# Values of image tokens computed from staged image patches, with the value bias added to the residual by GpSimd

## The chip, the cores and the metric

The kernel runs on one core of a Trainium2 chip. The metric is device time in microseconds (us) of one execution. Inputs and outputs are float32. Matrix products that need float32 accuracy are made from float32 numbers split into a high and a low part in the `float32r` format ("hi" and "lo"): a product takes three matmuls (hi·hi, hi·lo, lo·hi).

## The reference

Eight images of 224x224 pixels are cut into 1024 patches of 7x7, each patch becomes a token of 256 numbers, 77 text tokens follow, and one transformer layer with two experts per image works on the 1101 tokens.

```python
h = einsum('bnd,ed->bne', patches, W) + b + pos          # 1024 image tokens
h = concatenate([h, txt], axis=1)                        # 1101 tokens
x = layernorm(h)                                         # (h - mean) / sqrt(var + eps)
q, k, v = x @ Wq.T + bq, x @ Wk.T + bk, x @ Wv.T + bv
mask = (q[:, :, 0] != 0) & (k[:, :, 0] != 0)
prob = where(mask, softmax(where(mask, q @ k.T / 16, -1e9)), 0)
h = h + (prob @ v) @ Wo.T + bo
h = h + ffn(layernorm(h))     # mean of tokens -> router -> 2 of 8 experts -> layernorm
```

## The kernel before

All 8 images of 9 token tiles (128 tokens each, the last has 77 text tokens) stay on the chip in `Z`, one slot of 256 numbers per partition and tile. The tiles of an image are worked on in 3 chunks (c) of 3 tiles (j). The kernel has a setup, a first pass for image 0, an attention phase of 24 bodies (one for each image b and chunk c), a router, and the FFN.

Setup folds the weights: `A` (from Wq and Wk) makes scores out of the layer norm's output directly, and `fold` holds Wv and Wo multiplied together, with 4 further columns: q and k of column 0 for the mask, and a term for the softmax shift. `WV_hi` and `WV_lo` are its split (L779, L780). `v_bias` is the bias row of those 260 columns.

The order of the work in a body is written out by hand for each engine, and every step waits on counting semaphores; each engine works its list in order. A body does attention for chunk (b, c) and, between it, prepares chunk c of the next image (b+1). What TensorE does in a body (L1293 to L1352), with the steps that the prediction speaks of:

- `turn_probs(b, c, 0)`, then `scores_of(b, c, 1)`, the three patch embeddings of the next image (`embed`, L1188) between the thirds of `attend(b, c, 0)`;
- `turn_probs(b, c, 1)`, `scores_of(b, c, 2)`, `turn_xn` (transposes of the next image's normalised tokens), `queries`, `attend(b, c, 1)`;
- `values(b+1, c, 0)` (L1200): V of one tile, 6 matmuls of 260 columns (`three`, 2 halves x 3) with the transposed tokens `xT_hi`, `xT_lo` as one operand and `WV_hi`, `WV_lo` as the other; `turn_probs(b, c, 2)`;
- `scores_of` of the next chunk's tile 0, `values(b+1, c, 1)`, `values(b+1, c, 2)`, `attend(b, c, 2)`.

`turn_probs` of a tile waits for that tile's exponentials (`exp_tile`, L601, on ScalarE), which wait for `shift` (L858) on VectorE, which waits for the scores. Before the next body's `turn_probs`, VectorE works off (L942 to L966): `finish(b, c, 1)` (L885: residual plus attention output, then moments), `value_sum` and `low_v` of tile 0, `PT_lo` of tile 2 in three parts (L933), `shift` of the next chunk's tile 0, `value_sum` and `low_v` of tiles 1 and 2, `finish(b, c, 2)`. `value_sum` (L827) adds the row `v_bias` to the product in PSUM; ScalarE copies it to `V_hi` (`split_v`, L589); `low_v` (L835) takes `V_lo` as the difference, and fills `q_zero`, `c_row` and `mask`.

GpSimd (L515 to L520) runs per body `ln1_and_bo(b+1, c)` (L479: reciprocal deviations `rs1`, for which VectorE's `normal1`, L812, waits; then `bo_row` added to three tiles of `Z`) and three times `ln2_sum` (L490: the second layer norm's statistics and a running sum of its output in `acc`, one slot per image). In the last body TensorE sums `acc` over the partitions for 7 images (`sum_tokens`, L1269, L1351).

The patches of an image lie, transposed and with their hi and lo parts stacked (98 partitions), in slots 4 to 7 of that image in `Z` until `add_tokens` (L789) writes the tokens there.

In the first pass image 0 goes through embedding, normalisation, transposes and values chunk by chunk with nothing beside it (TensorE L1277 to L1291, ScalarE L607 to L617, VectorE L901 to L923, GpSimd L509 to L513).

## Time and profile before

| | us |
|---|---|
| median of 3 runs | 1147.81 |
| lowest, highest | 1146.97, 1150.44 |
| the profiled execution | 1145.92 |
| its span, first to last instruction | 1143.9 |
| start of the first attention body | 65.0 |
| start of the last tile's attention in the last body | 700.7 |

In the rows below, a timeline row gives the start and the length of an instruction (or of a run of alike ones, with their count behind the x) in us; what stands in brackets is the time the engine was idle before it and what released it. A matmul is pipelined: its row's length is its latency, and the next one starts before it ends. What a matmul costs TensorE in a full stream is the distance from its start to the next start. A float32 matmul that is not split shows as two records. A windows row gives, for one stretch, each engine's busy time with the number of its instructions, and the clock granted to TensorE as a share of 2.4 GHz.

### The profile page before, as it was taken

How to read it: one execution, taken by the hardware profiler on the slowest of the kernel's cores; microseconds unless marked ns; L12 is line 12 of the kernel's file. 1: busy time of each engine (PE TensorE's matmuls, PEld its weight loads, DVE VectorE, ACT ScalarE, POOL GpSimd, SP SyncE). 2: the span in 40 equal slices, each digit the busy share in tenths (PEclk: the TensorE clock that was granted, in tenths of full speed). 3: DMA queues.
4: the chain of work that ended last, by engine and by line, in shares of the span. 5: the costliest groups of instructions: out<-in, count | busy, mean ns of one | idle time of the engine just before them, and what ended most of it. 6: DMA issues, size and time to landing. Idle time of an engine off the chain costs nothing.

```text
span 1143.9 us, 21876 instructions
## 1 busy us (share of the span) xinstructions
PE 1105.8 (97%) x8106; PEld 1095.2 (96%) x8106; DVE 891.0 (78%) x2269; ACT 540.9 (47%) x1130; POOL 468.8 (41%) x794
## 2 busy tenths in 40 slices
PE   6689999999999999999999999899999999999998
PEld 5689999999999999999999998799999999999997
DVE  5867777777777777877777654788888898888885
ACT  3233334333333433334333333666766766766752
POOL 4324333334333334443334233553544453454541
PEclk9799999999999999999999998999999999999999
DMA  5000000000000000000000000503030312303000
...
## 3 DMA queue, kind: packets, MB, share of 16 engines
...
q14 instruction: 40, 0.32, 0.1%
...
## 4 chain that ended last, share of the span: by engine, by line
PE 91%; DVE 4%; DMA 2%; POOL 1%; SPq 1%; issue 1%; ACT 0%; DVEq 0%; ACTq 0%; POOLq 0%
PE ps L1184 43%; PE ps L1253 20%; PE ps L1426 17%; PE ps L1123 8%; DMA posb<-in_L_tok_pos 1%; PE ps L1190 1%; DVE h_lo L1002 1%; PE ps L1191 1%; DMA w_raw<-in_L_ffn_W 1%; POOL w_hi L551 1%; DVE w_lo L979 0%; PE ps L1272 0%; DVE xn L817 0%; SPq L364 0%; POOL x2s L538 0%
## 5 line engine op out<-in xcount | busy, mean ns | idle before, releaser
L1253 PE MATMUL ps<-V_hi,PT_hi 128*128 128x256 f32 (+3 forms) x648 | 183.7, 284 | 0.0
L1253 PE MATMUL ps<-V_hi,PT_lo 128*128 128x256 f32 (+3 forms) x648 | 183.6, 283 | 0.0
L1253 PE MATMUL ps<-V_lo,PT_hi 128*128 128x256 f32 (+3 forms) x648 | 183.5, 283 | 0.0
L604 ACT ACTIVATE probs<-ps,smax 128x1101 f32<-128x1101 f32 (+1 forms) x72 | 85.0, 1180 | 189.3 <-DVE smax L869 189.3
L1426 PE MATMUL ps<-w_hi,h_hi 128*128 128x256 f32 (+1 forms) x576 | 166.2, 288 | 1.5 <-DVE h_lo L1002 1.2
L1426 PE MATMUL ps<-w_hi,h_lo 128*128 128x256 f32 (+1 forms) x576 | 161.6, 281 | 0.0
L1426 PE MATMUL ps<-w_lo,h_hi 128*128 128x256 f32 (+1 forms) x576 | 161.2, 280 | 0.0
L706 ACT ACTIVATE gel<-ps,b_sb 128x384 f32<-128x384 f32 (+1 forms) x192 | 106.5, 555 | 101.6 <-PE ps L1184 84.6
L1184 PE MATMUL ps<-xT_hi,G_hi 128*128 128x368 f32 (+1 forms) x432 | 149.0, 345 | 1.3 <-DVE G_lo L854 1.3
L1002 DVE TENSOR_TENSOR h_lo<-gel,h_hi 128x384 fp32r<-128x384 f32 (+1 forms) x192 | 123.2, 685 | 27.5 <-ACT h_hi L709 27.4
L1184 PE MATMUL ps<-xT_lo,G_hi 128*128 128x368 f32 (+1 forms) x432 | 142.9, 331 | 0.0
L1184 PE MATMUL ps<-xT_hi,G_lo 128*128 128x368 f32 (+1 forms) x432 | 142.8, 331 | 0.0
L865 DVE TENSOR_REDUCE smax<-ps 128x1 f32<-128x1101 f32 (+1 forms) x72 | 93.7, 1301 | 48.9 <-PE ps L1184 48.9
L1184 PE MATMUL ps<-xf_hi,w_hi 128*128 128x384 f32 (+1 forms) x384 | 127.2, 331 | 4.0 <-DVE w_lo L974 2.6
L1184 PE MATMUL ps<-xf_hi,w_lo 128*128 128x384 f32 (+1 forms) x384 | 127.1, 331 | 0.0
L1184 PE MATMUL ps<-xf_lo,w_hi 128*128 128x384 f32 (+1 forms) x384 | 127.1, 331 | 0.0
L495 POOL TENSOR_SCALAR ve<-mv 128x1 f32<-128x1 f32 (+1 forms) x72 | 16.0, 222 | 257.7 <-DVE mv L899 257.7
L1253 PEld LDWEIGHTS ps<-V_lo,PT_hi 128*128 128x128 f32 (+3 forms) x648 | 121.0, 187 | 0.0
L1253 PEld LDWEIGHTS ps<-V_hi,PT_lo 128*128 128x128 f32 (+3 forms) x648 | 121.0, 187 | 0.0
L1253 PEld LDWEIGHTS ps<-V_hi,PT_hi 128*128 128x128 f32 (+3 forms) x648 | 120.6, 186 | 0.0
L933 DVE TENSOR_TENSOR PT_lo<-ps,PT_hi 128x384 fp32r<-128x384 f32 x216 | 106.1, 547 | 13.3 <-ACT PT_hi L625 13.3
L625 ACT ACTIVATE PT_hi<-ps 128x384 fp32r<-128x384 f32 x216 | 90.1, 490 | 54.3 <-PE ps L1123 54.3
...
## 6 DMA issues: line engine op xcount, KB each, us to landing
...
```

The lines of the kernel that those rows point to most:

```text
L495: pool.tensor_scalar(ve2[0:r, j:j + 1], mv2[0:r, j, 1:2], EPS, None, ALU.add).then_inc(ve2_done, 1)
L551: pool.tensor_scalar(w2_at(w2_hi, 0, k), w2_at(w2_raw, 0, k), route_w[:, k:k + 1], None, ALU.mult).then_inc(w2_hid, 1)
L604: act.activation(probs[0:r, 0:S].rearrange("p (a b) -> p a b", b=SW), scores[0:r], ACT.Exp, bias=smax[0:r, j, 2:3], scale=SCALE, accum_out ...
L625: act.activation(PT_hi[:, TC * u:TC * (u + 1), :].rearrange("p a b -> p (a b)"), ps[:, TB[u], 0:CW], ACT.Copy).then_inc(t_hi, 1)
L706: act.activation(gel[:, f % 4, 0:w], ps[:, f % 4, 0:w], ACT.Gelu, bias=b1_sb[:, b * NF + f:b * NF + f + 1]).then_inc(gelu_done, 1)
L865: dve.reduce_max(smax[0:r, j, 0:1], scores[0:r], AX_XY).then_inc(max_done, 1)
L933: dve.tensor_tensor(PT_lo[:, s, :].rearrange("p a b -> p (a b)"), ps[:, TB[u], 0:CW], PT_hi[:, s, :].rearrange("p a b -> p (a b)").bitcast ...
L1002: dve.tensor_tensor(h_lo[:, slot(c, f), 0:w], gel[:, f % 4, 0:w], h_hi[:, slot(c, f), 0:w].bitcast(F32), ALU.subtract).then_inc(h_lod, 1)
L1123: return pe.transpose(dst[:, 0:rows], src[0:rows], ident[0:rows, 0:rows])
L1184: m = pe.matmul(dst, lhs[a][h], rhs[r][h], start=(n == 0), stop=(n == 3 * DH - 1))
L1253: m = pe.matmul(ps[0:r, OB, 0:D], PT[0:kr, kt, 0:r], v_at(V, b, kt, kr), start=(n == 0), stop=(n == 3 * NT - 1))
L1426: ins = pe.matmul(y_psum(j, r), H[:, slot(c, f), j * P:j * P + r], w2_at(W, b, k)[:, q * D:(q + 1) * D], start=(i == 0), stop=(i == 3 * NF ...
```

## The change

V of an image token is linear in its patch, but for the factor of its layer norm. The change takes V of image tokens of images 1 to 7 from the patches:

- Setup: `fold` is centred (the mean of its rows taken off, `cm`), so that the mean of the layer norm needs no subtraction. `wvs` is the patch embedding matrix times the centred fold (98x260, split). `VP` is the position rows (`posb`, with the patch bias) times the centred fold, for the 8 image tiles.
- In a body, ScalarE copies a chunk's patches to `pst` (`stage`) before VectorE writes tokens over them. `values` of an image tile is then 2 matmuls of 98 rows and 260 columns in place of 6 of 128 rows. `value_sum` adds `VP` in place of `v_bias`. `split_v` and `low_v` multiply by `rs1`. The text tile keeps its 6 matmuls.
- The value bias leaves V. As a row of probabilities sums to 1, it is added to the residual, times the mask: `add_value_bias` on GpSimd, two operations on each of 72 tiles, in the body after the one that made the chunk's values, behind `ln2_sum` of tile 0. The add of `bo_row` now counts `bo_done`, and `zb_ready`, for which `finish` waits, is counted by the new add.
- `acc` has two slots in place of eight and is not cleared; `sum_tokens` of an image runs in the first body of the next image, behind the add of the last tile, before `scores_of(b, 0, 2)`.

```diff
+        def from_patches(b, c, j):
+            return b > 0 and c * TC + j < NIT
+        def v_scale(b, c, j):
+            r = nrows(c, j)
+            return rs1[0:r, j:j + 1] if from_patches(b, c, j) else ones[0:r, 0:1]
...
-                    pool.tensor_tensor(z_at(t + j, r), z_at(t + j, r), bo_row[0:r, :], ALU.add).then_inc(zb_ready, 1)
+                    pool.tensor_tensor(z_at(t + j, r), z_at(t + j, r), bo_row[0:r, :], ALU.add).then_inc(bo_done, 1)
+            def add_value_bias(b, c):
+                t = b * NT + c * TC
+                for j in range(TC):
+                    r = nrows(c, j)
+                    pool.wait_ge(v_info, 3 * (t + j + 1))
+                    pool.wait_ge(bo_done, t + j + 1)
+                    if t + j:
+                        pool.wait_ge(zb_ready, t + j)
+                    pool.tensor_scalar(vbm[0:r, :], v_bias[0:r, 0:D], row_at(mask, b, c, j, r), None, ALU.mult
+                                       ).then_inc(vb_masked, 1)
+                    pool.wait_ge(vb_masked, t + j + 1)
+                    pool.tensor_tensor(z_at(t + j, r), z_at(t + j, r), vbm[0:r, :], ALU.add).then_inc(zb_ready, 1)
...
+            ln1_and_bo(0, 0)
+            pool.wait_ge(cm_copied, 1)
+            pool.wait_ge(su_done, 1)
+            pool.tensor_tensor(fold[:], fold[:], cm.unsqueeze(1).to_broadcast([P, DH, VW]), ALU.add).then_inc(centred, 1)
+            for c in range(1, NC):
+                ln1_and_bo(0, c)
             for c in range(NC):
-                ln1_and_bo(0, c)
+                add_value_bias(0, c)
...
+                if c == 0 and b:
+                    add_value_bias(b, NC - 1)
+                elif c and has_next:
+                    add_value_bias(b + 1, c - 1)
...
-                act.activation(v_at(V_hi, b, c * TC + j, r), vf[0:r, j % 2, 0:D], ACT.Copy).then_inc(v_hi, 1)
+                act.activation(v_at(V_hi, b, c * TC + j, r), vf[0:r, j % 2, 0:D], ACT.Copy, scale=v_scale(b, c, j)
+                               ).then_inc(v_hi, 1)
+            def stage(b, c):
+                n = min(TC, NIT - c * TC) * P
+                act.wait_ge(v_ready, b * NT + c * TC)
+                act.activation(pst[:, 0:n], patches(b, c * CW, n), ACT.Copy).then_inc(staged, 1)
...
+            def copy_VP(s, banks):
+                act.wait_ge(vp_ready, s + 1)
+                act.activation(VP[:, 2 * s:2 * s + 2, :], ps[:, banks[0]:banks[1] + 1, 0:VW], ACT.Copy).then_inc(vp_done, 1)
...
+            act.wait_ge(cm_ready, 1)
+            act.activation(cm, ps[:, 0, 0:VW], ACT.Copy, scale=-1.0 / D).then_inc(cm_copied, 1)
+            copy_posT(0, 1)
+            copy_posT(1, 2)
             for c in range(NC):
                 for j, bank in enumerate(TB):
                     split_xt(0, c, j, bank)
                 for j in range(TC):
                     split_v(0, c, j)
+                if c:
+                    copy_VP(c - 1, (AUX, OB))
+            copy_posT(2, OB)
+            copy_posT(3, T0)
             split_g(0, 0)
             act.wait_ge(pt_even, NPG // 2)
             act.wait_ge(pt_odd, NPG // 2)
             exp_tile(0, 0, 0)
+            copy_VP(2, (AUX, OB))
+            copy_VP(3, (T1, T2))
...
+                    if j == 0 and has_next:
+                        stage(b + 1, c)
...
-                dve.tensor_tensor(vf[0:r, j % 2, :], ps[0:r, bank, 0:VW], v_bias[0:r, :], ALU.add).then_inc(v_f, 1)
+                if from_patches(b, c, j):
+                    dve.wait_ge(vp_done, NIT // 2)
+                    dve.tensor_tensor(vf[0:r, j % 2, :], ps[0:r, bank, 0:VW], VP[0:r, c * TC + j, :], ALU.add
+                                      ).then_inc(v_f, 1)
+                else:
+                    dve.tensor_copy(vf[0:r, j % 2, :], ps[0:r, bank, 0:VW]).then_inc(v_f, 1)
...
-                dve.tensor_scalar(qz, vf[0:r, j % 2, D:D + 1], 0.0, None, ALU.not_equal).then_inc(v_info, 1)
-                dve.tensor_copy(row_at(c_row, b, c, j, r), vf[0:r, j % 2, D + 2:D + 3]).then_inc(v_info, 1)
+                sc = v_scale(b, c, j)
+                i = (b % 2) * NT + c * TC + j
+                dve.scalar_tensor_tensor(out=info[0:r, i, :], in0=vf[0:r, j % 2, D:D + 3], scalar=sc,
+                                         in1=v_bias[0:r, D:D + 3], op0=ALU.mult, op1=ALU.add).then_inc(v_info, 1)
                 dve.wait_ge(v_hi, t + 1)
-                dve.tensor_tensor(v_at(V_lo, b, c * TC + j, r), vf[0:r, j % 2, 0:D], v_at(V_hi, b, c * TC + j, r).bitcast(F32),
-                                  ALU.subtract).then_inc(v_lo, 1)
+                dve.scalar_tensor_tensor(out=v_at(V_lo, b, c * TC + j, r), in0=vf[0:r, j % 2, 0:D], scalar=sc,
+                                         in1=v_at(V_hi, b, c * TC + j, r).bitcast(F32), op0=ALU.mult, op1=ALU.subtract
+                                         ).then_inc(v_lo, 1)
+                dve.wait_ge(v_info, 3 * t + 1)
+                dve.tensor_scalar(qz, info_at(b, c, j, r, 0), 0.0, None, ALU.not_equal).then_inc(v_info, 1)
...
+                    pe.wait_ge(staged, (b - 1) * NC + c + 1)
+                    pe.wait_ge(ws_done, 1)
+                    p = pst[:, j * P:(j + 1) * P]
+                    pe.matmul(ps[:, bank, 0:VW], p, wvs_hi[:], start=True, stop=False)
+                    pe.matmul(ps[:, bank, 0:VW], p, wvs_lo[:], start=False, stop=True).then_inc(v_ready, 1)
+                    return
...
+            def turn_pos(s, bank):
+                for T in (2 * s, 2 * s + 1):
+                    for h in range(DH):
+                        k = (T % 2) * DH + h
+                        m = turn(ps[:, bank, k * P:(k + 1) * P], posb[:, T, h * P:(h + 1) * P], P)
+                m.then_inc(vp_turned, 1)
+            def pos_values(s, banks):
+                pe.wait_ge(vp_copied, s + 1)
+                for T, bank in zip((2 * s, 2 * s + 1), banks):
+                    for h in range(DH):
+                        m = pe.matmul(ps[:, bank, 0:VW], posT_at(T)[:, h * P:(h + 1) * P], fold[:, h, :],
+                                      start=(h == 0), stop=(h == DH - 1))
+                m.then_inc(vp_ready, 1)
...
+            pe.wait_ge(h_done, 1)
+            for h in range(DH):
+                m = pe.matmul(ps[:, 0, 0:VW], ones[:], fold[:, h, :], start=(h == 0), stop=(h == DH - 1))
+            m.then_inc(cm_ready, 1)
+            pe.wait_ge(h_done, 2)
+            pe.wait_ge(posb_done, 1)
+            turn_pos(0, 1)
+            pe.wait_ge(h_done, 3)
+            turn_pos(1, 2)
             pe.wait_ge(h_done, NIT)
             for c in range(NC):
                 for j, bank in enumerate(TB):
                     turn_xn(0, c, j, bank)
                 if c:
+                    pe.wait_ge(centred, 1)
+                    if c == 2:
+                        pe.wait_ge(vp_done, 1)
+                    pos_values(c - 1, (AUX, OB))
                     pe.wait_ge(v_f, c * TC)
+                else:
+                    pe.wait_ge(cm_copied, 1)
+                    pe.wait_ge(vp_copied, 2)
                 for j, bank in enumerate(SB):
                     values(0, c, j, bank)
+            pe.wait_ge(vp_done, 2)
+            turn_pos(2, OB)
+            turn_pos(3, T0)
+            for h in range(DH):
+                m = pe.matmul(ps[0:KD, T1, 0:VW], wt_sb[:, h].rearrange("p a k -> p (a k)"), fold[:, h, :],
+                              start=(h == 0), stop=(h == DH - 1))
+            m.then_inc(ws_ready, 1)
             pe.wait_ge(v_f, NT)
             queries(0, 0)
             scores_of(0, 0, 0)
+            pos_values(2, (AUX, OB))
+            pe.wait_ge(ws_done, 1)
+            pos_values(3, (T1, T2))
+            pe.wait_ge(vp_done, NIT // 2)
...
+                    pe.wait_ge(acc_done, b * NT)
+                    sum_tokens(b - 1)
...
-                elif c == NC - 1:
-                    pe.wait_ge(acc_done, (NB - 1) * NT)
-                    for e in range(NB - 1):
-                        sum_tokens(e)
```

## Rows read from the trace of the kernel before

**Rows 1.** The page: busy time by engine, and one of the costliest groups
```profile
PE 1105.8 (97%) x8106; PEld 1095.2 (96%) x8106; DVE 891.0 (78%) x2269; ACT 540.9 (47%) x1130; POOL 468.8 (41%) x794
...
L625 ACT ACTIVATE PT_hi<-ps 128x384 fp32r<-128x384 f32 x216 | 90.1, 490 | 54.3 <-PE ps L1123 54.3
```
**Rows 2.** Windows, one body: length, busy time of each engine, PEclk, DMA
```profile
308.89:336.25 27.36, 27.36 (x206) 27.33 (x205) 21.62 (x67) 10.49 (x23) 10.48 (x20) 1.00 0.01 1
```
**Rows 3.** Timeline of TensorE in the setup and the first pass
```profile
20.43 1.89 PE L1149 MATMUL ps<-wk_sb,wq_sb 128*128 128x256 f32 x8
...
50.14 0.56 PE L1184 MATMUL ps<-WV_hi,xT_hi 128*128 128x260 f32 x1 [2.71 <-DVE xT_lo L823]
...
65.02 1.21 PE L1123 MATMUL ps<-ident,probs 128*128 128x128 f32 x9 [3.29 <-ACT probs L604]
```
**Rows 4.** Timeline of TensorE: values of two tiles, attention, next body's first transposes
```profile
331.61 0.28 PE L1184 MATMUL ps<-WV_hi,xT_hi 128*128 128x260 f32 x1
...
333.03 0.27 PE L1253 MATMUL ps<-V_hi,PT_hi 128*128 128x256 f32 x1
...
336.25 1.15 PE L1123 MATMUL ps<-ident,probs 128*128 128x128 f32 x9
```
**Rows 5.** Timeline of TensorE: a patch embedding and the matmul behind it
```profile
340.28 0.29 PE L1190 MATMUL ps<-wt_hi,Z_r 98*128 98x256 f32 x1
...
340.52 0.28 PE L1253 MATMUL ps<-V_hi,PT_hi 128*128 128x256 f32 x1
```
**Rows 6.** Timeline of VectorE, the last third of the same body
```profile
327.17 0.48 DVE L892 SCALAR_TENSOR_TENSOR Z<-ps,smax,Z 128x256 f32<-128x256 f32 x1 [0.35 <-PE ps L1253]
...
329.23 0.43 DVE L844 TENSOR_TENSOR V_lo<-vf,V_hi 128x256 fp32r<-128x256 f32 x1 [0.24 <-ACT V_hi L592]
...
331.88 1.30 DVE L865 TENSOR_REDUCE smax<-ps 128x1 f32<-128x1101 f32 x1 [0.57 <-PE ps L1184]
333.21 0.16 DVE L867 TENSOR_TENSOR smax<-smax,c_row 128x1 f32<-128x1 f32 x1
333.41 0.21 DVE L869 TENSOR_SCALAR smax<-c_row,smax 128x1 f32<-128x1 f32 x1
```
**Rows 7.** Timeline of ScalarE in the same stretch
```profile
328.78 0.42 ACT L592 ACTIVATE V_hi<-vf 128x256 fp32r<-128x256 f32 x1 [2.12 <-DVE vf L833]
...
333.66 1.19 ACT L604 ACTIVATE probs<-ps,smax 128x1101 f32<-128x1101 f32 x1 [3.32 <-DVE smax L869]
334.74 0.19 ACT L604 ACTIVATION_READ_ACCUMULATOR probs<-ps,smax 128x1 f32 x1
```
**Rows 8.** Groups by line: ScalarE copies without and with a per-partition factor
```profile
L649 ACT ACTIVATE w_hi<-w_raw 128x1024 fp32r<-128x1024 f32 x15 | 15.8, 1053 | 3.5 <-DMA w_raw<-in_L_ffn_W 3.5
...
L656 ACT ACTIVATE w_hi<-w_raw,route_w 128x1024 fp32r<-128x1024 f32 x14 | 15.3, 1143 | 2.1 <-DMA w_raw<-in_L_ffn_W 2.1
```
**Rows 9.** Timeline of GpSimd, in the first pass and in the attention phase
```profile
45.37 2.27 POOL L488 TENSOR_TENSOR Z<-Z,bo_row 128x256 f32<-128x256 f32 x3 [3.08 <-DVE xn L817]
...
345.07 0.24 POOL L482 TENSOR_SCALAR ve<-mv 128x3 f32<-128x3 f32 x1 [4.47 <-DVE mv L810]
```
**Rows 10.** Timeline of TensorE in the last body
```profile
697.61 3.23 PE L1272 MATMUL ps<-ones,acc 128*128 128x1 f32 x28
700.70 0.32 PE L1253 MATMUL ps<-V_hi,PT_hi 128*77 128x256 f32 x1
```
**Rows 11.** Timeline of VectorE in the last body
```profile
698.33 1.46 DVE L933 TENSOR_TENSOR PT_lo<-ps,PT_hi 128x384 fp32r<-128x384 f32 x3
```
**Rows 12.** Windows, a stretch of the setup and one of the first pass
```profile
20.00:22.00 2.00, 2.00 (x14) 1.82 (x13) 1.45 (x3) 0.00 (x0) 2.00 (x4) 1.00 0.18 44
...
39.00:41.00 2.00, 2.00 (x12) 2.00 (x11) 2.00 (x9) 0.00 (x0) 2.00 (x3) 0.50 0.00 0
```
**Rows 13.** Timeline of GpSimd in the setup
```profile
22.60 4.53 POOL L476 TENSOR_TENSOR posb<-posb,bt_row 128x2048 f32<-128x2048 f32 x1
```
**Rows 14.** Timeline of VectorE in the first pass
```profile
47.18 0.74 DVE L844 TENSOR_TENSOR V_lo<-vf,V_hi 128x256 fp32r<-128x256 f32 x1
```

More of the change, by code:

```diff
@@ L86, in build @@
         ph = ExitStack()
-        acc = sb("acc", [P, NB, D], F32, ph)
+        acc = sb("acc", [P, 2, D], F32, ph)
         xT_hi = sb("xT_hi", [P, 2, DH, SE], F32R, ph)
@@ L133, in build @@
         q_zero = sb("q_zero", [P, 2], F32, ph)
-        c_row = sb("c_row", [P, 2 * NT], F32, ph)
+        info = sb("info", [P, 2 * NT, 3], F32, ph)
+        VP = sb("VP", [P, NIT, VW], F32, ph)
+        pst = sb("pst", [KD, CW], F32R, ph)
+        wvs_hi = sb("wvs_hi", [KD, VW], F32R, ph)
+        wvs_lo = sb("wvs_lo", [KD, VW], F32R, ph)
         ph.close()
@@ L215, in build @@
         v_info = sem("v_info")
+        cm_ready = sem("cm_ready")
+        cm_copied = sem("cm_copied")
+        centred = sem("centred")
+        vp_turned = sem("vp_turned")
+        vp_copied = sem("vp_copied")
+        vp_ready = sem("vp_ready")
+        vp_done = sem("vp_done")
+        ws_ready = sem("ws_ready")
+        ws_hi = sem("ws_hi")
+        ws_done = sem("ws_done")
+        staged = sem("staged")
+        bo_done = sem("bo_done")
+        vb_masked = sem("vb_masked")
+        sum_done = sem("sum_done")
         g_ready = sem("g_ready")
@@ L457, in _ @@
             pool.memset(mv1[:], 0.0).then_inc(c_zero, 1)
-            pool.memset(acc[:], 0.0).then_inc(c_zero, 1)
             for X in (xT_hi, xT_lo):
@@ L503, in ln2_sum @@
                 wait_apart(pool, nmr2_done, t + 1)
+                a = acc[0:r, b % 2, :]
+                if c == 0 and j == 0:
+                    if b > 1:
+                        pool.wait_ge(sum_done, b - 1)
+                    pool.tensor_scalar(a, z_at(t, r), rs, nm, ALU.mult, ALU.add).then_inc(acc_done, 1)
+                    return
                 pool.tensor_scalar(x2t[0:r, :], z_at(t, r), rs, nm, ALU.mult, ALU.add).then_inc(x2_done, 1)
-                wait_apart(pool, x2_done, t + 1)
-                a = acc[0:r, bass.ds(b, 1), :].rearrange("p o d -> p (o d)")
+                wait_apart(pool, x2_done, t - b)
+                wait_apart(pool, acc_done, t)
                 pool.tensor_tensor(a, a, x2t[0:r, :], ALU.add).then_inc(acc_done, 1)
-            pool.wait_ge(c_zero, 9)
+            pool.wait_ge(c_zero, 8)
             pool.wait_ge(ld_rows, 16 * 3)
             pool.tensor_scalar(br_row[:], br_row[:], -1.0, None, ALU.mult).then_inc(br_neg, 1)
+            ln1_and_bo(0, 0)
[4 more added lines that the diff above has]
+                ln1_and_bo(0, c)
             for c in range(NC):
-                ln1_and_bo(0, c)
+                add_value_bias(0, c)
             def body(b, c, has_next):
@@ L794, in add_tokens @@
                     if T < NIT:
+                        if b:
+                            dve.wait_ge(staged, (b - 1) * NC + c + 1)
                         dve.wait_ge(h_ready, b * NIT + T + 1)
@@ L922, in _ @@
             low_g(0, 0)
+            dve.wait_ge(ws_ready, 1)
+            dve.tensor_copy(wvs_hi[:], ps[0:KD, T1, 0:VW]).then_inc(ws_hi, 1)
+            dve.wait_ge(ws_hi, 1)
+            dve.tensor_tensor(wvs_lo[:], ps[0:KD, T1, 0:VW], wvs_hi[:].bitcast(F32), ALU.subtract).then_inc(ws_done, 1)
             shift(0, 0, 0)
@@ L1271, in sum_tokens @@
                 for h in range(DH):
-                    m = pe.matmul(ps[:, h, b:b + 1], acc[:, b, h * P:(h + 1) * P], ones[:, 0:1],
+                    m = pe.matmul(sum_col(h, b), acc[:, b % 2, h * P:(h + 1) * P], ones[:, 0:1],
                                   start=True, stop=True)
-                return m
+                m.then_inc(sum_done, 1)
+            def turn_pos(s, bank):
[11 more added lines that the diff above has]
+                m.then_inc(vp_ready, 1)
             pe.wait_ge(pt_even, NPG // 2)
@@ L1315, in body @@
                 turn_probs(b, c, 1, [[(h_done, hn + 2)], [(h_done, hn + nh)], []] if has_next else [[], [], []])
+                if c == 0 and b:
+                    pe.wait_ge(acc_done, b * NT)
+                    sum_tokens(b - 1)
                 scores_of(b, c, 2)
@@ L1371, in _ @@
             for h in range(DH):
-                col = ps[:, h, NB - 1:NB]
-                pe.matmul(col, acc[:, NB - 1, h * P:(h + 1) * P], ones[:, 0:1], start=True, stop=False)
+                col = sum_col(h, NB - 1)
+                pe.matmul(col, acc[:, (NB - 1) % 2, h * P:(h + 1) * P], ones[:, 0:1], start=True, stop=False)
                 pe.matmul(col, Z[0:rl, last, h * P:(h + 1) * P], rstd2[0:rl, last:last + 1], start=False, stop=False)
```

25 lines of the change are left out of this document (20 added, 5 removed).

## The prediction

> **What bounds the kernel now.** I read the page first, then windows over one body, then the timelines of all engines in it, then those of the first pass and of the last body. TensorE is busy for 97% of the span, VectorE for 78%, GpSimd for 41% [rows 1]. In a body of 27.36 us TensorE has no idle time at its full clock, and VectorE is busy for 21.62 us [rows 2]. So the attention phase goes at TensorE's pace, and a matmul taken out there shortens it, as long as VectorE's list, of which 5.7 us are free, doesn't take over. In the first pass it is otherwise: TensorE waits there, 2.71 us for VectorE before the values of image 0's last chunk and 3.29 us for ScalarE before the first body [rows 3]. What is put into that pass and is not under such a wait is paid in full.
>
> **The matmuls taken out.** A row's length (0.28 us) is latency, and 224 matmuls at 0.28 would promise 63 us that aren't there, since the rows overlap. From 331.61 to 333.03 there are 12 matmuls of 260 columns: 0.118 us each, 0.71 for a tile's six [rows 4]. The new pair has 98 rows and 260 columns; its nearest row is the patch embedding, also a pair on 98 rows, 0.24 us from its start to the next matmul [rows 5]. A tile saves 0.47 us. Three tiles of a body with c = 0 or 1 give 1.41, two of one with c = 2 give 0.94, and 56 image tiles (8 tiles of 7 images) give **-26.3 us**.
>
> **VectorE's chain in a body.** The saved time lies between the end of `attend(b, c, 1)` and the next body's first transposes. In this stretch VectorE must get from `finish` of tile 1 through `V_lo` (329.23) and the parts of `PT_lo` to the maximum of the next scores (331.88), and ScalarE through the exponentials, read out at 334.93, for which the transposes at 336.25 wait [rows 4, 6, 7]. They have 1.3 us to spare today. After the change the transposes come up at 336.25 - 1.41 = 334.84. The scores for the maximum are ready 0.47 earlier, at 331.41. VectorE was ready at 331.88 - 0.57 = 331.31 [rows 6], and is delayed: `V_hi` takes a per-partition factor, which costs 0.09 us on a larger tile [rows 8] (bounds: 0 and 0.09; I take 0.09); `V_lo` gets a third operand, from nothing to 0.05 (the 0.48 of the form in `finish` against the 0.43 here [rows 6]; I take 0.05); `q_zero` moves behind `V_lo`, and `mask` waits for it, 0.20 from start to start in a dependent pair [rows 6], less what it cost ahead of `V_lo`, 0.07: 0.13. That is 0.27, so the maximum starts at 331.58, the exponentials are read at 334.63, and 0.2 us remain. By this sum nothing stalls. But 0.2 is no more than the error of its pieces, so I put in 0.1 us for each of 21 bodies: **+2.1 us**, between 0 and 4.2.
>
> **Other work in the bodies.** `stage` copies 98x384 elements on ScalarE, no more than the 0.49 of a `PT_hi` copy of 384 [rows 1], ahead of a wait such as the 3.32 us before the exponentials [rows 7]: nothing, and 0.49 a body on the chain if that wait were gone. `add_tokens` now waits for it, but stands behind `shift`, which waits for 18 matmuls of scores. `value_sum` reads `VP` in place of `v_bias`, of the same size: nothing. `add_value_bias` makes 6 operations a body; at 2.27/3 = 0.76 us each [rows 9] that is 4.5, on an engine busy for 10.48 of 27.36 [rows 2]. Queued behind it are `ln2_sum` of tiles 1 and 2 and then `rs1`, for which `normal1` waits, with the engine idle for 4.47 us ahead of it [rows 9]; and `finish` uses what it adds a body later. Nothing, then, while GpSimd's idle time lasts. No DMA is added, removed or moved, and the FFN keeps its work. The cleared `acc` lay beside the loads.
>
> **The sums of tokens.** 28 records took 697.61 to 700.70, 3.1 us for 7 images [rows 10]; as 0.44 us in the first body of 7 images they stay on TensorE: +3.1. `acc_done` is then met: GpSimd has two sets of transposes, 18 score matmuls and an attention's 27 for one `ln2_sum`. In the last body the last attention no longer stands behind them, but behind the first third of `PT_lo`, 698.33 + 0.55 = 698.9 [rows 11] in place of 700.70: -1.8. Net **+1.3 us**.
>
> **The first pass.** A float32 matmul of 256 columns costs 1.89/4 = 0.47 us at full clock [rows 3, 12], a transpose 1.15/9 = 0.13 [rows 4], a ScalarE copy of 520 elements 0.49 x 520/384 = 0.66 by the copy of 384 [rows 1].
> - GpSimd adds `cm` to 520 elements of `fold` ahead of `rs1` of chunk 1: 4.53 x 520/2048 = 1.15 [rows 13], say 1.2.
> - `low_v` of six tiles, 0.18 each as above without the factor on ScalarE: 1.1.
> - `copy_VP(0)` stands ahead of `split_xt` of chunk 2, and `pos_values(1)`, 4 x 0.47, ahead of that chunk's values: 0.66 + 1.9, less 0.3 that runs beside the split. 2.3. The wait of 2.71 is no cover, since VectorE's chain moves along.
> - `copy_VP(1)`, 8 transposes and 2 float32 matmuls stand between image 0's last value and `queries`: 0.66 + 1.0 + 0.94 = 2.6.
> - `pos_values(2)` and `(3)` take 3.8 us where TensorE idled 3.29; the copies behind the exponentials, 1.3, end later. 1.3.
>
> Together **+8.5 us**. `cm`, the first transposes and `pos_values(0)`, 3.9 in all, I leave to TensorE's earlier waits. From 39 to 41 us the granted clock was 0.50, the level of 1.2 GHz [rows 12]; were it so under all the new work, the third, fourth and fifth lines would grow by 1.9, 1.9 and 3.0 (7.6 less 3.29 and 1.3): 15. The low end is 5, where the second and third lines vanish under the wait; for the forecast's own range I take 5 to 11, the top with some 40% of that growth.
>
> **The sum.** -26.3 + 2.1 + 1.3 + 8.5 = -14.4 on the profiled execution's 1145.92 gives 1131.5. The median, 1147.81, is 1.89 above that execution, for which no part of the change is a reason: **1133.4 us**. With the low and high values of the stalls and the first pass (0 and 5; 4.2 and 11) the forecast's own range is 1128 to 1138.
>
> **A rule that speaks against it.** In the first pass one `V_lo` took 0.74 us in place of 0.43, while GpSimd added `bo_row` (45.37 to 47.64) [rows 6, 9, 14]; in the body, `V_lo` has GpSimd's large operations beside it only if `add_value_bias` slips past its place. The Trainium skill ("SBUF — State Buffer", section "Who interferes with whom") says that a VectorE instruction with two SBUF inputs and a GpSimd instruction that reads SBUF exclude each other, the later one waiting until the first is done; the 0.74 agrees with it. By that rule alone the new adds could hold up every `V_lo`, and the change would come out as in the second rival.
>
> **Rivals.** (1) VectorE's chain takes over: the 0.2 us of spare time is really minus 0.5, and the transposes of the next body wait for the exponentials. For it: VectorE's 21.62 us in a body of 25.95 are 83%, before what it is given. Against: its waits for TensorE shrink first. 21 x 0.5 = 10.5 in place of 2.1: 1141.8.
> (2) **Slower**: GpSimd's adds lock out VectorE. If each of three `V_lo` in a body waits for a whole operation of 0.76, that is 2.3 less the spare 0.2, 2.1 x 21 = 44 us: 1175. It decides from (26.3 - 8.5 - 1.3)/21 = 0.8 us a body on. For it: the 0.74 [rows 14]. Against: in the body the adds end before the `V_lo` of tile 0 begins, and those of tiles 1 and 2 come when GpSimd has nothing to do until the next `finish`.
> (3) The first pass runs its new work at the clock of 1.2 GHz: 15 in place of 8.5, 1139.9. For it: that stretch [rows 12]. Against: new matmuls fill the pauses.
>
> **Chances.** The forecast 0.70, (1) 0.13, (2) 0.05, (3) 0.12. A measurement tells 0.3%, 3.4 us, from no change, so faster means under 1144.4: the forecast, (3) and half of (1), 0.88. Half of (1) falls within 0.3%, 0.07; slower is (2), 0.05. The range from 1125 to 1143 takes in the forecast's own, (3), and the nearer half of (1), and some luck in the first pass.
>
> **What would show it.** Right: a body with c = 0 of 26.4 us (27.36 - 1.41 + 0.44), with TensorE at full clock and without idle time; pairs of `pst` at 0.12 us distance; the first body starting near 73.5. Wrong: idle time of TensorE before `turn_probs` released by the exponentials (1); `V_lo` or the `info` operation lengthened beside GpSimd (2); granted clock 0.50 through the first pass and a first body after 78 (3).

## The result and the profile after

The changed kernel takes 1131.78 us (median of 4 runs, 1131.53 to 1134.81) against 1147.39 for the kernel before in the same comparison: a ratio of 0.9871, 95% interval 0.9838 to 0.9904. The forecast was 1133.4. The profiled execution took 1131.76 us, 14.16 less than the one of before; the sum had said 14.4 less. The two agree more closely than their terms do.

The page's busy times answer to [rows 1]:

```profile
PE 1094.6 (97%) x7938; PEld 1077.3 (95%) x7938; DVE 912.8 (81%) x2271; ACT 556.6 (49%) x1160; POOL 581.3 (51%) x930
```

GpSimd has 112 us more to do, VectorE 22, TensorE 11 less. Windows over the three bodies of one image (columns as in [rows 2]):

```profile
150.22:176.90 26.68, 26.55 (x198) 26.32 (x196) 22.78 (x65) 10.95 (x25) 14.74 (x25) 1.00 0.00 1
176.90:202.98 26.08, 25.91 (x193) 25.68 (x193) 22.42 (x65) 10.97 (x25) 15.42 (x26) 1.00 0.01 2
202.98:229.03 26.05, 26.05 (x194) 25.40 (x195) 21.94 (x64) 11.06 (x25) 15.40 (x26) 1.00 0.01 2
```

Before, these bodies took 27.4, 27.1 and 26.7. By the matmuls and the token sums alone they should take 26.4, 25.7 and 25.8, so each is some 0.3 us too long. TensorE and ScalarE at the end of a body with c = 0 (the timelines, as in [rows 4, 7]):

```profile
334.17 0.28 PE L1369 MATMUL ps<-V_hi,PT_lo 77*128 77x256 f32 x1
334.57 0.88 PE L1232 MATMUL ps<-ident,probs 128*128 128x128 f32 x6
```
```profile
333.25 1.18 ACT L685 ACTIVATE probs<-ps,smax 128x1101 f32<-128x1101 f32 x1 [3.35 <-DVE smax L974]
334.33 0.19 ACT L685 ACTIVATION_READ_ACCUMULATOR probs<-ps,smax 128x1 f32 x1
```

After the last matmul of the attention at 334.17 the transposes could come 0.12 later, at 334.29. They come at 334.57, 0.05 after ScalarE's sum is read out (334.52): 0.28 us of waiting for the exponentials. What made those late is in the timelines of VectorE (as in [rows 6]) and of GpSimd in the same body:

```profile
328.80 0.48 DVE L946 SCALAR_TENSOR_TENSOR V_lo<-vf,rs,V_hi 128x256 fp32r<-128x256 f32 x1
329.20 0.14 DVE L950 TENSOR_SCALAR q_zero<-info 128x1 f32<-128x1 f32 x1
...
330.97 0.59 DVE L987 TENSOR_TENSOR smax<-mask,smax 128x1 f32<-128x1 f32 x1
331.48 1.29 DVE L970 TENSOR_REDUCE smax<-ps 128x1 f32<-128x1101 f32 x1
```
```profile
323.00 0.95 POOL L536 TENSOR_SCALAR vbm<-v_bias,mask 128x256 f32<-128x256 f32 x1
324.04 0.73 POOL L539 TENSOR_TENSOR Z<-Z,vbm 128x256 f32<-128x256 f32 x1
...
327.92 0.74 POOL L539 TENSOR_TENSOR Z<-Z,vbm 77x256 f32<-77x256 f32 x1
328.74 0.23 POOL L546 TENSOR_SCALAR ve<-mv 128x1 f32<-128x1 f32 x1
...
330.81 0.73 POOL L564 TENSOR_TENSOR acc<-acc,x2t 128x256 f32<-128x256 f32 x1
```

`mask_sum` multiplies one number per partition, 0.15 us elsewhere. Here it takes 0.59, until GpSimd's addition to `acc` ends, at 331.54. That addition is late because `add_value_bias` runs from 323.00 to 328.66, and `ln2_sum` of tile 1, whose moments are there at 327.84, stands behind it. In the same body of the kernel before, `mask_sum` met only the addition's last 0.12 us, and took 0.15:

```profile
331.15 0.15 DVE L882 TENSOR_TENSOR smax<-mask,smax 128x1 f32<-128x1 f32 x1
```
```profile
330.53 0.74 POOL L507 TENSOR_TENSOR acc<-acc,x2t 128x256 f32<-128x256 f32 x1
```

`mask_sum` is held like this with c = 0 alone, for images 1 to 6. In all bodies with c = 1 and 2 of these 21 the same addition holds another operation of one number per partition, `full_max`, the addition of the shift's term to the maximum: 0.38 to 0.65 us in place of 0.16. The body behind the one above, c = 1:

```profile
358.40 0.65 DVE L972 TENSOR_TENSOR smax<-smax,info 128x1 f32<-128x1 f32 x1
```
```profile
358.30 0.73 POOL L564 TENSOR_TENSOR acc<-acc,x2t 128x256 f32<-128x256 f32 x1
```

The first pass, TensorE (as in [rows 3]):

```profile
27.83 0.58 PE L1299 MATMUL ps<-wt_hi,Z_r 98*128 98x256 f32 x1 [1.19 <-DVE v_bias L877]
...
51.01 3.68 PE L1403 MATMUL ps<-fold,Z 128*128 128x260 f32 x8 [2.54 <-issue]
...
59.13 1.09 PE L1232 MATMUL ps<-ident,posb 128*128 128x128 f32 x8 [2.29 <-ACT VP L673]
...
72.12 1.20 PE L1232 MATMUL ps<-ident,probs 128*128 128x128 f32 x9 [0.77 <-ACT VP L673]
```

From the first embedding to the first body it is 44.29 us; before it was 65.02 - 29.11 = 35.91. TensorE waits three times for `VP`: at 59.13 and 72.12 by the rows, and at 51.01 because `pos_values(1)` waits for `copy_VP(0)`, which ends at 50.90.

Where the 14.16 us came from, by the two profiles: first embedding 1.28 earlier (a load landed sooner; in the second profile of the changed kernel it starts at 29.36, so this is chance); first pass +8.38; the 21 bodies of images 0 to 6 -17.76 (568.90 to 551.14); the first two bodies of image 7 +0.55, of which 0.45 are the sums of image 6's tokens and the rest is waiting; the last body up to its last attention -1.79; that attention itself -1.52; the rest of the span -0.21; around the span -0.53.

### The profile page after: what moved, and what is told of

Its sections match the earlier page's. It is cut to its first block, busy times and chain, and to the rows that moved or that the text cites. A ratio compares the mean times of both kernels' runs of the same rounds, so it can differ in the third digit from the quotient of the medians.

```text
span 1130.2 us, 21911 instructions
## 1 busy us (share of the span) xinstructions
PE 1094.6 (97%) x7938; PEld 1077.3 (95%) x7938; DVE 912.8 (81%) x2271; ACT 556.6 (49%) x1160; POOL 581.3 (51%) x930
## 4 chain that ended last, share of the span: by engine, by line
PE 81%; DVE 11%; ACT 3%; issue 2%; DMA 1%; POOL 1%; SPq 1%; DVEq 0%; POOLq 0%; ACTq 0%
PE ps L1293 36%; PE ps L1582 17%; PE ps L1369 17%; PE ps L1232 8%; ACT probs L685 2%; DVE smax L970 2%; DVE PT_lo L1042 1%; DMA posb<-in_L_tok_pos 1%; DVE V_lo L946 1%; PE ps L1299 1%; DVE h_lo L1111 1%; PE ps L1300 1%; ACT V_hi L659 1%; DVE Z L997 1%; DMA w_raw<-in_L_ffn_W 1%
## 5 line engine op out<-in xcount | busy, mean ns | idle before, releaser
L1111 DVE TENSOR_TENSOR h_lo<-gel,h_hi 128x384 fp32r<-128x384 f32 (+1 forms) x192 | 122.9, 683 | 27.1 <-ACT h_hi L802 26.9
L630 POOL TENSOR_SCALAR ve<-mv 128x1 f32<-128x1 f32 (+1 forms) x72 | 22.2, 309 | 208.6 <-DVE mv L1124 208.6
L1582 PEld LDWEIGHTS ps<-w_hi,h_hi 128*128 128x128 f32 (+1 forms) x576 | 105.6, 183 | 1.6 <-DVE h_lo L1111 1.0
L1582 PEld LDWEIGHTS ps<-w_hi,h_lo 128*128 128x128 f32 (+1 forms) x576 | 106.1, 184 | 0.0
```

The costliest lines, as they stand in the source:

```text
L630: pool.tensor_scalar(ve3[0:r, j:j + 1], mv3[0:r, j, 1:2], EPS, None, ALU.add).then_inc(ve3_done, 1)
L1111: dve.tensor_tensor(h_lo[:, slot(c, f), 0:w], gel[:, f % 4, 0:w], h_hi[:, slot(c, f), 0:w].bitcast(F32), ALU.subtract).then_inc(h_lod, 1)
L1582: ins = pe.matmul(y_psum(j, r), H[:, slot(c, f), j * P:j * P + r], w2_at(W, b, k)[:, q * D:(q + 1) * D], start=(i == 0), stop=(i == 3 * NF ...
```

## The experiments

Theory A: GpSimd's later additions hold up VectorE's short operations. Theory B: VectorE's own longer list uses up its spare time. Each ratio is against runs of the kernel before beside it on the same chip (their medians were 1146.54 to 1147.86) and goes by all runs of both, so it is not the quotient of two rows of the table. Two profiles of one kernel differ by up to 1.7 us in the first pass, while the 21 bodies repeat within 0.4, so the bodies decide. A floor is what the matmuls and the token sums alone take: 26.4, 25.7 and 25.8. The table has typical lengths for c = 0, 1, 2, the sum of 21 bodies, the first pass from first embedding to first body, the median and the ratio.

| kernel | bodies | 21 | first pass | us | ratio (95%) |
|---|---|---|---|---|---|
| before | 27.40, 27.13, 26.72 | 568.90 | 35.91 | 1147.39 | 1 |
| changed | 26.71, 26.07, 26.04 | 551.14 | 44.29 | 1131.78 | 0.9871 (0.9838 to 0.9904) |
| changed, again | 26.71, 26.12, 26.05 | 551.49 | 42.58 | 1132.25 | 0.9877 (0.9856 to 0.9897) |
| e1, no bias added | 26.42, 25.72, 26.00 | 546.97 | 42.75 | 1126.29 | 0.9831 (0.9814 to 0.9848) |
| e2, `q_zero` early | 26.46, 25.72, 25.83 | 546.14 | 44.31 | 1128.06 | 0.9835 (0.9818 to 0.9851) |
| e3, two-operation bias | 26.46, 25.72, 26.00 | 547.57 | 42.53 | 1130.90 | 0.9870 (0.9853 to 0.9888) |
| e5, `VP` early | 26.70, 26.08, 26.05 | 551.24 | 39.65 | 1128.93 | 0.9855 (0.9837 to 0.9872) |
| e8, one-tensor sum | 26.43, 25.74, 26.00 | 547.59 | 44.64 | 1128.45 | 0.9832 (0.9809 to 0.9855) |
| e6, bias late | 26.43, 25.78, 26.06 | 547.85 | 44.77 | 1130.18 | 0.9855 (0.9829 to 0.9881) |
| e9, late, two tensors | 26.86, 26.15, 26.27 | 554.73 | 44.25 | 1136.92 | 0.9915 (0.9896 to 0.9933) |
| e4, six matmuls again | 27.86, 27.15, 26.73 | 571.84 | 42.60 | 1152.11 | 1.0048 (1.0029 to 1.0067) |
| e2 + e3 + e5 | 26.42, 25.72, 25.81 | 545.47 | 41.49 | 1123.85 | 0.9796 (0.9771 to 0.9820) |
| and queries first | 26.42, 25.72, 25.81 | 545.75 | 39.84 | 1122.71 | 0.9787 (0.9765 to 0.9809) |

**No bias (e1).**

```diff
-pool.tensor_tensor(z_at(t + j, r), z_at(t + j, r), bo_row[0:r, :], ALU.add).then_inc(bo_done, 1)
+pool.tensor_tensor(z_at(t + j, r), z_at(t + j, r), bo_row[0:r, :], ALU.add).then_inc(zb_ready, 1)
-for c in range(NC):
-    add_value_bias(0, c)
...
-if c == 0 and b:
-    add_value_bias(b, NC - 1)
-elif c and has_next:
-    add_value_bias(b + 1, c - 1)
```

> Leaves out the addition of the masked value bias to the residual (54 operations of GpSimd less per two images; the bias is missing from the output). Bodies of the changed kernel are 26.70, 26.12 and 26.03 us for c = 0, 1, 2; by the matmuls alone they would be 26.4, 25.7 and 25.8, so some 0.3 us of a body is a stall. Theory A (GpSimd's later adds stretch VectorE's short operations with two SBUF inputs, mask_sum from 0.15 to 0.59 us and full_max from 0.16 to 0.47): both fall back to 0.15 and 0.16 in the bodies, a body gets 0.2 to 0.3 us shorter, 21 bodies 4 to 6 us: 1126 to 1128 us. Theory B (VectorE's own longer list, V_hi with a factor, V_lo with a third operand, q_zero behind V_lo, uses up the spare time): the bodies stay within 0.05 us, and the time at 1131 to 1132 us.

VectorE and ScalarE in the same body of image 3:

```profile
328.70 0.15 DVE L981 TENSOR_TENSOR smax<-mask,smax 128x1 f32<-128x1 f32 x1
328.76 1.30 DVE L964 TENSOR_REDUCE smax<-ps 128x1 f32<-128x1101 f32 x1
```
```profile
331.62 0.19 ACT L679 ACTIVATION_READ_ACCUMULATOR probs<-ps,smax 128x1 f32 x1
```

`mask_sum` is back at 0.15, the sum is read out at 331.81, and the transposes come at 332.02, when TensorE is free: 0.21 us to spare. The bodies with c = 0 and 1 fall to the length of their matmuls. `full_max` is back at 0.16 too. The bodies with c = 2 stay at 26.00, 0.2 too long, so theory A is not all: 4.2 us of the 21 bodies go with the bias. (The operations left out are 18 an image; the 54 above is a slip.)

**`q_zero` early (e2).**

```diff
+dve.wait_ge(v_info, 3 * t + 1)
+dve.tensor_scalar(qz, info_at(b, c, j, r, 0), 0.0, None, ALU.not_equal).then_inc(v_info, 1)
 dve.wait_ge(v_hi, t + 1)
 dve.scalar_tensor_tensor(out=v_at(V_lo, ...
-dve.wait_ge(v_info, 3 * t + 1)
-dve.tensor_scalar(qz, info_at(b, c, j, r, 0), 0.0, None, ALU.not_equal).then_inc(v_info, 1)
```

> q_zero goes back ahead of V_lo, behind info and under the wait for V_hi, and mask no longer waits for a q_zero just before it. Theory B: VectorE's list ahead of the maximum is 0.15 to 0.18 us shorter for tile 0, a body as much: 21 x 0.15 = 3.2 us less, about 1128.5 us. Theory A: in the bodies with c = 0 the end of mask_sum is set by the end of GpSimd's add (331.54 in the changed kernel), so an earlier start changes nothing there: 0 to 0.05 us a body, at most 1 us, 1131 us.

All three bodies fall, by 0.25, 0.35 and 0.21, more than B's 0.15 and against A. VectorE's and GpSimd's timelines say why:

```profile
328.22 0.15 DVE L946 TENSOR_SCALAR q_zero<-info 128x1 f32<-128x1 f32 x1
328.32 0.49 DVE L948 SCALAR_TENSOR_TENSOR V_lo<-vf,rs,V_hi 128x256 fp32r<-128x256 f32 x1
...
330.30 0.15 DVE L987 TENSOR_TENSOR smax<-mask,smax 128x1 f32<-128x1 f32 x1
```
```profile
330.33 0.74 POOL L564 TENSOR_TENSOR acc<-acc,x2t 128x256 f32<-128x256 f32 x1
```

`mask_sum` now begins 0.03 us before the addition, instead of 0.16 after it, and takes 0.15. I had fixed the end of `mask_sum` to the end of the addition; only the later of the two waits. The list and the lock are one cause in two halves: the list made `mask_sum` come second, and with c = 1 `full_max`, which is at 0.16 here in all bodies but one. With c = 2 it is the list alone: `full_max` still takes 0.60 to 0.66 there, and the bodies are at 25.83 even so. In the changed kernel and in e1 the text tile's values start 0.24 us after the matmul ahead of them. They wait for the second part of `PT_lo`, which `q_zero` delays; in the changed kernel, VectorE and then TensorE:

```profile
382.14 0.55 DVE L1042 TENSOR_TENSOR PT_lo<-ps,PT_hi 128x384 fp32r<-128x384 f32 x1
```
```profile
382.51 0.28 PE L1316 MATMUL ps<-wvs_lo,pst 98*128 98x260 f32 x1
382.75 0.34 PE L1293 MATMUL ps<-WV_hi,xT_hi 128*77 128x260 f32 x1
```

In e2 the distance is 0.13.

**Two operations in one instruction (e3).**

```diff
-pool.tensor_scalar(vbm[0:r, :], v_bias[0:r, 0:D], row_at(mask, b, c, j, r), None, ALU.mult
+pool.tensor_scalar(vbm[0:r, :], v_bias[0:r, 0:D], row_at(mask, b, c, j, r), 0.0, ALU.mult, ALU.add
```

> The masked bias is made with two operations in one instruction (times the mask, plus 0.0) in place of one. In the changed kernel the one with a single operation takes 0.92 to 0.95 us for 128 x 256 elements and the one with two, of the same size, 0.55. If the form is the reason, three of them are 1.1 us shorter, add_value_bias takes 4.5 us in place of 5.7, and ln2_sum of tile 1 starts 0.3 to 0.9 us earlier, as soon as finish of tile 1 lets it. Theory A: its add then ends ahead of mask_sum, which takes 0.15 us again, and 0.2 to 0.3 us a body comes back: 1126 to 1128 us. Theory B: the bodies stay, 1131 to 1132 us. If the length is not due to the form, 0.93 stays and so does the time.

The group of this operation by line, from 100 to 600 us, in the changed kernel and then here:

```profile
L536 POOL TENSOR_SCALAR vbm<-v_bias,mask 128x256 f32<-128x256 f32 x51 | 47.8, 938 | 6.3 <-POOL Z L539 6.3
```
```profile
L536 POOL TENSOR_SCALAR vbm<-v_bias,mask 128x256 f32<-128x256 f32 x51 | 24.5, 480 | 6.3 <-POOL Z L539 6.3
```

The form halves it, 0.94 to 0.48 us, and c = 0 and 1 go to their floor as in e1. With c = 0 `ln2_sum` of tile 1 again waits only for its moments; with c = 1 and 2 it still comes straight behind the bias, but earlier. With c = 2 its addition now meets `mask_sum` (0.59), which costs nothing, as those bodies wait for `PT_lo`. The median missed theory A's range and moved by 1 us only; its runs spread from 1127.1 (the profiled one) to 1131.6.

**A sum that reads one tensor (e8).**

```diff
-pool.tensor_tensor(a, a, x2t[0:r, :], ALU.add).then_inc(acc_done, 1)
+pool.tensor_scalar(a, x2t[0:r, :], 1.0, 0.0, ALU.mult, ALU.add).then_inc(acc_done, 1)
```

> In place of the addition to acc (two tensors read, 0.73 us) GpSimd writes a scaled copy of x2t (one tensor read, some 0.5 us), at the same place and as late as in the changed kernel; the sums of tokens that the router gets are left out by this. If only GpSimd's operations that read two large tensors hold VectorE up: mask_sum takes 0.15 us in place of 0.59 and full_max 0.16 in place of 0.47 to 0.65, the bodies are 26.4, 25.7 and 26.0 as without the bias, 21 bodies 547 to 547.6 us (551.1 to 551.5 in the changed kernel). If any large GpSimd operation that reads SBUF does it: mask_sum still takes 0.35 to 0.4 us, and the bodies are 26.5 to 26.6 and 25.9, 549 to 550.5 us.

VectorE, and GpSimd beside it:

```profile
329.65 0.27 DVE L987 TENSOR_TENSOR smax<-mask,smax 128x1 f32<-128x1 f32 x1
```
```profile
329.51 0.41 POOL L564 TENSOR_SCALAR acc<-x2t 128x256 f32<-128x256 f32 x1
```

With everything as late as in the changed kernel, and only this operation shorter, the bodies with c = 0 and 1 lose their wait. So it is this addition that held them. But `mask_sum` still lasts until the operation's end at 329.92: an operation that reads one large tensor holds VectorE up too. "Only two tensors" fell; the hold is short enough not to matter.

**The bias late, with one tensor read (e6) and with two (e9).**

```diff
 ln2_sum(b, c, 0)
+ln2_sum(b, c, 1)
 if c == 0 and b:
     add_value_bias(b, NC - 1)
 elif c and has_next:
     add_value_bias(b + 1, c - 1)
-ln2_sum(b, c, 1)
 ln2_sum(b, c, 2)
...
-pool.tensor_scalar(vbm[0:r, :], v_bias[0:r, 0:D], row_at(mask, b, c, j, r), None, ALU.mult
+pool.tensor_tensor(vbm[0:r, :], v_bias[0:r, 0:D], row_at(mask, b, c, j, r).to_broadcast([r, D]), ALU.mult
```

The last two lines are e9's alone.

> add_value_bias stands behind ln2_sum of tile 1 in place of ahead of it, so that its six operations lie beside VectorE's maximum and shift of the next tile and beside V_lo of tiles 1 and 2. If GpSimd's operations stretch VectorE's operations with two SBUF inputs (what the second rival of the prediction priced): mask_sum, full_max, info or V_lo grow by 0.2 to 0.7 us each where they meet, and a body gets 0.1 to 0.7 us longer, 1134 to 1146 us in all. If only the lateness of ln2_sum of tile 1 mattered: it is on time again, the bodies are 26.4, 25.7 and 26.0 as without the bias, and the time 1126 to 1128 us.

> As the version with add_value_bias behind ln2_sum of tile 1, but the masked bias is made by an operation that reads two tensors (the bias and the mask, spread over the row), which should be no longer than 0.95 us. There, with one tensor read, 19 V_lo that began beside it took 0.48 us, no longer than alone. If reading two tensors is what holds VectorE up: V_lo, info and mask_sum that meet it last 0.3 to 0.7 us longer, and a body grows by 0.2 to 0.8 us against 26.4, 25.8 and 26.05, that is 1134 to 1146 us, the price that the prediction's second rival gave as a whole operation. If it isn't: no operation changes, and the bodies stay within 0.1 us, 1129 to 1131 us.

A `V_lo` in e6 and the GpSimd operation under way:

```profile
335.31 0.48 DVE L946 SCALAR_TENSOR_TENSOR V_lo<-vf,rs,V_hi 128x256 fp32r<-128x256 f32 x1
```
```profile
334.61 1.14 POOL L536 TENSOR_SCALAR vbm<-v_bias,mask 77x256 f32<-77x256 f32 x1 [0.20 <-POOL Z L539]
```

And in e9:

```profile
310.24 0.69 DVE L946 SCALAR_TENSOR_TENSOR V_lo<-vf,rs,V_hi 128x256 fp32r<-128x256 f32 x1 [0.94 <-ACT V_hi L659]
```
```profile
309.91 0.73 POOL L539 TENSOR_TENSOR Z<-Z,vbm 128x256 f32<-128x256 f32 x1
```

In e6 no `V_lo` is longer, `mask_sum` at most 0.39 and `full_max` at most 0.34 where they meet the new operations, and the bodies with c = 0 and 1 are nearly at their floor: what had mattered was the late `ln2_sum`. The median, 1130.18, lies in neither range; the first pass of this profile is 2.2 us longer than in the second one of the changed kernel. In e9 the bias operation is shorter (0.61 us), yet `mask_sum` takes 0.51, `full_max` 0.35, and 19 `V_lo` that began 0.4 us before the end of an addition take 0.68 to 0.70. A body grows by 0.2 to 0.4 us against e6, and the kernel takes 1136.92 us, within what was expected. The second rival's mechanism exists; its price per meeting is 0.2 to 0.4 us here, what is left of the GpSimd operation. A whole operation was met once: in e8 a `V_lo` that began 0.02 us after an addition of 0.74 took 1.00.

**Six matmuls again (e4).**

```diff
-pe.matmul(..., p, wvs_hi[:], start=True, stop=False)
-pe.matmul(..., p, wvs_lo[:], start=False, stop=True).then_inc(v_ready, 1)
+for k in range(3):
+    pe.matmul(..., p, wvs_hi[:], start=True, stop=False)
+    m = pe.matmul(..., p, wvs_lo[:], start=False, stop=True)
+m.then_inc(v_ready, 1)
```

> The changed kernel, but each pair of value matmuls runs three times, so that an image tile has six again (the last pair gives the same values). 56 tiles x 4 x 0.118 = 26.4 us of TensorE come back. If the bodies of the changed kernel hold 0.3 us of waiting for VectorE each, the first 0.3 us of them fill it: bodies of 27.85, 27.15 and 26.75 us, 21 of them some 572 us, 21 us more than 551.1, 1152 to 1154 us in all. If they hold no waiting (the matmuls removed were worth less than 0.47 us a tile): the bodies grow by the whole 1.41 and 0.94 us, 577 us for 21, 1157 to 1159 us.

21 bodies take 571.84 us, 20.70 more: of the 26.4 us put back, 5.7 fill waiting. This takes the price of 0.47 us a tile as given; the version with three edits below, whose bodies hold no waiting, bears it out, as its 545.47 is 26.37 less. So the bodies of the changed kernel hold 5.7/21 = 0.27 us of waiting each.

**`VP` early (e5).**

```diff
 split_xt(0, c, j, bank)
+if c:
+    copy_VP(c - 1, (AUX, OB))
 for j in range(TC):
     split_v(0, c, j)
-if c:
-    copy_VP(c - 1, (AUX, OB))
```

> In the first pass ScalarE copies VP ahead of the three V_hi of its chunk in place of behind them; it is idle there for some 3 us. If the two terms of the first pass (2.3 us ahead of the last chunk's values, 2.6 ahead of the queries) come from the place of these copies on ScalarE, TensorE's idle times of 2.54 us (at 51.01) and 2.29 us (at 59.13), both ended by VP, go, the last chunk's values start at about 52 in place of 54.18, and the first body some 3 to 4.5 us earlier, at 68 to 69 in place of 72.12: 1127.5 to 1129 us. If these terms are the matmuls themselves, which TensorE has to do in any case, the first body moves by less than 1 us. The bodies are the same in both cases.

TensorE, without the first two waits for `VP`:

```profile
51.20 2.28 PE L1403 MATMUL ps<-fold,Z 128*128 128x260 f32 x8
53.80 0.37 PE L1293 MATMUL ps<-WV_hi,xT_hi 128*128 128x260 f32 x1 [0.32 <-DVE xT_lo L918]
...
56.03 1.04 PE L1232 MATMUL ps<-ident,posb 128*128 128x128 f32 x8
```

From the first embedding (29.45) the first body comes at 39.65 us, 2.9 earlier than in the second profile of the changed kernel, just under the range, and 4.6 earlier than in the first, just over it. The last chunk's values gain less than the queries, since they wait for `xT_lo` soon after.

**All three, and the queries first.**

```diff
+queries(0, 0)
 turn_pos(2, OB)
 turn_pos(3, T0)
 ...
-queries(0, 0)
```

That is the second edit on TensorE; on ScalarE the copies of the positions move behind `split_g` likewise.

> The three edits that helped, together: q_zero ahead of V_lo, the masked bias with two operations in one instruction, VP copied ahead of V_hi in the first pass. If TensorE alone sets the length of a body once both of VectorE's delays are short enough: 26.4 to 26.45, 25.70 and 25.80 us for c = 0, 1, 2, together 545.5 to 546.2 us for 21 bodies (551.1 in the changed kernel), and the first pass 39.5 us from the first embedding (44.3): 1122 to 1124.5 us. If the gains of the first two were one and the same and the first pass only lost its stretch at the lower clock: 1125 to 1127 us.

> The kernel with the three edits, and in the first pass the eight transposes of the positions and the matmuls of the patch weights stand behind the queries in place of ahead of them, with ScalarE's copies behind the split of the queries. They are 1.9 us, and TensorE is idle for 1.32 us behind the queries: if the last term of the first pass is their place, the first body starts another 1.0 to 1.4 us earlier, 1121 to 1123.5 us; if the copies then hold up the scores or the exponentials, no change.

Windows of one image with the three edits:

```profile
147.35:173.74 26.39, 26.39 (x198) 26.36 (x197) 22.15 (x65) 11.04 (x25) 13.52 (x25) 1.00 0.00 1
173.74:199.44 25.70, 25.70 (x195) 25.67 (x194) 22.26 (x65) 10.95 (x25) 14.08 (x26) 1.00 0.01 2
199.44:225.25 25.81, 25.81 (x196) 25.38 (x195) 21.75 (x65) 11.21 (x26) 14.20 (x26) 1.00 0.01 2
```

TensorE is busy throughout, and the bodies are 26.4, 25.7 and 25.8. At 1123.85 us (1121.71 to 1125.61) the version with the three edits beats the kernel before and the changed one. Its first pass, 41.49, missed the 39.5: the last chunk's values and the eight transposes behind them ran at a granted clock of 0.50 in this profile (1.89 us for the transposes, 1.04 in e5). Putting the queries first added nothing that can be told: the first pass (39.84) is as long as e5's (39.65), because TensorE then idles 1.29 us before the queries, where the moved work had been.

## Why the prediction was right, and where it was not

**Matmuls taken out, -26.3: right.** The 21 bodies of e4 and of the version with three edits differ by 26.37 us. With both of VectorE's delays gone, 21 bodies are 568.90 - 545.47 = 23.4 us shorter, where -26.3 and six images' sums at 0.44 make -23.7.

**VectorE's chain, +2.1 with bounds of 0 and 4.2: the step that failed.** Some 5.7 us were given back (by e4 and by the three edits together), outside the bounds. For a body with c = 0, the only one that the prediction worked out, the sum for VectorE's own list was good: it left 0.2 us to spare, and e1, where GpSimd adds nothing, shows 0.21. Two things were missing. The smaller, 1.5 us (e1 against the three edits): with c = 2 the later `q_zero` delays `PT_lo`, for which the text tile's values wait. The larger, 4.2 us by e1, was a cost from another engine. The prediction costed `add_value_bias` at nothing "while GpSimd's idle time lasts". GpSimd's total had room, but the place did not: its six operations took 5.7 us instead of 4.5 (the multiplication 0.94 instead of 0.76, and 0.1 to 0.2 between operations), so `ln2_sum` of tile 1 was pushed back and its addition landed on `mask_sum` and, with c = 1, on `full_max`. It took both, GpSimd's lateness and VectorE's: with c = 0 and 1, e2 removes the wait by VectorE's list alone, and e1, e3 and e8 by GpSimd's alone.

**The rivals.** TensorE did wait for the exponentials, as in (1), for 0.28 us rather than 0.5. And GpSimd did lock VectorE out, as in (2), but through a 128x1 product or sum and an addition that the change had only delayed, not through `V_lo` and the new additions. No `V_lo` in the 21 bodies of the changed kernel is longer than 0.49. The prediction's other sign of (2) did show: 10 of 62 `info` operations (128x3) took 0.30 to 0.46 in place of 0.21. Such an `info` still ends before `V_hi` is there, for which `V_lo` waits in any case, so it cost nothing:

```profile
328.26 0.42 DVE L943 SCALAR_TENSOR_TENSOR info<-vf,rs,v_bias 128x3 f32<-128x3 f32 x1
```

I had priced the lock on `V_lo` alone, and not on the short operations between the scores and the exponentials. The rule cited there (the Trainium skill, "SBUF — State Buffer", section "Who interferes with whom") makes no exception for small operations, and the 0.59 us agree with it. The 19 `V_lo` of e6 that took 0.48 beside the single-operation multiplication do not, and there the measurement decides.

**The sums, +1.3: right.** A body with c = 0 of image 0, without a sum, is 0.39 us shorter than the later ones where nothing else waits (26.05 and 26.40 to 26.46 in e1); seven of them are 2.7 (3.1 forecast). The last attention stands 688.80 - 671.97 = 16.83 us behind its body's start, 18.62 before: -1.79, forecast -1.8, behind the first third of `PT_lo` as said:

```profile
688.80 0.34 PE L1369 MATMUL ps<-V_hi,PT_hi 128*77 128x256 f32 x1 [1.14 <-DVE PT_lo L1042]
```

**The first pass, +8.5: right, by 8.4 in one profile and 6.7 in another.** Four profiles of kernels that share TensorE's order in this pass take 42.5 to 42.8 us, five 44.2 to 44.8. In the changed kernel's first profile `pos_values(1)` runs at a granted clock of 0.50 (1.2 GHz; 3.68 us), in the second at 1.00 (1.99 us):

```profile
52.00:54.00 2.00, 2.00 (x6) 1.61 (x5) 0.59 (x3) 0.00 (x0) 1.72 (x3) 0.50 0.05 8
```
```profile
52.00:54.00 2.00, 1.48 (x7) 1.33 (x8) 1.93 (x9) 1.17 (x4) 1.72 (x3) 1.00 0.00 0
```

That is rival (3) on a small scale. By stages, in the first and the second profile: to the values of the second chunk +2.3 and +2.3 (forecast 1.7), to those of the last +3.0 and +1.5 (2.9), to the queries +2.0 and +1.9 (2.6), to the first body +1.1 and +1.0 (1.3). There is luck in the stage to the queries: before, the last chunk's values ran at a granted clock of 0.50 (50.5 to 53.3), 0.217 us apart, and now mostly at 1.00, 0.12 apart, which is some 1.4 us by 14 of them. The fold's addition took 1.30 (1.2 forecast). The copies' place was a real term: e5 gets 2.9 us back.

**Not foreseen: -1.5 in the last attention.** Before, the granted clock fell to 0.50 in it, after 28 one-column matmuls; now these are gone and it stays at 1.00. A window of each, before and after:

```profile
702.00:705.00 3.00, 3.00 (x16) 3.00 (x15) 0.00 (x0) 0.00 (x0) 0.00 (x0) 0.50 0.18 35
```
```profile
689.00:692.00 3.00, 3.00 (x27) 3.00 (x27) 0.74 (x3) 2.48 (x6) 1.76 (x4) 1.00 0.25 59
```

The attention took 4.76 us before and 3.1 to 3.3 in all twelve profiles behind the change. That the one-column matmuls caused the fall, no run shows. This, the 1.3 us earlier start, and 0.7 us in the rest of the time made up for the 3.8 us by which the 21 bodies missed their part of the forecast (-17.8, forecast -26.3 + 2.1 + 6 x 0.44 = -21.6): errors that cancelled, and so the total is right partly by luck.
